# Seven matmuls in each k step of the projections in place of twelve

### What is the reference?

```python
q = x @ wq.T + bq                      # x: layernorm of the input, (96, 1024)
k = x @ wk.T + bk
v = x @ wv.T + bv
q2, k2, v2 = q @ wiq.T + biq, k @ wik.T + bik, v @ wiv.T + biv     # 16 heads of 64
attn = softmax(q2 @ k2.T / 8 + mask)   # mask from the 3168 edges and their types
x = x + (attn @ v2) @ wo.T + bo
# then, with w1 (8, 4096, 1024) and w2 (8, 1024, 4096):
for e in range(8):
    out = out + combine[..., e, None] * (relu(xn @ w1[e].T) @ w2[e].T)
return x + out
```

### What does the change do?

In each k step the weight columns 0 to 511 go to the first bank and 512 to 767 to the second, each for a tile of 64 tokens (0 to 63, two column groups) and a tile of 32 tokens (64 to 95). The last 256 weight columns stay in group 3: after the two wide matmuls of the first bank come those of token tiles 0 and 1, after the two of the second bank that of token tile 2. In all there are seven matmuls in place of twelve; what is computed, where it lands in the banks, and all waits and counts stay.

```diff
--- before.py
+++ after.py
@@ -814,15 +814,14 @@
                     w = slot(gslot(g)).rearrange("p (k n) -> p k n", n=D)
                     for kk in range(GK):
                         k = GK * c + kk
-                        for q in range(THIRDS):
-                            out = a[:, 256 * q:256 * (q + 1)] if q < 2 else b[:, 0:256]
-                            first = k == 0 and q != 1
-                            for j in range(TOKENS):
-                                mm(out[T32 * j:T32 * (j + 1), :], actT[:, k, T32 * j:T32 * (j + 1)],
-                                   w[:, kk, 256 * q:256 * (q + 1)], start=first, stop=(k == KT - 1),
-                                   skip_group_check=True)
-                            last = mm(out[N:P, :], actT[:, k, T32 * q:T32 * (q + 1)], w[:, kk, WIDE:D],
-                                      start=first, stop=(k == KT - 1), skip_group_check=True)
+                        stop = k == KT - 1
+                        for out, lo, hi, groups in ((a, 0, HALF, (0, 1)), (b, HALF, WIDE, (2,))):
+                            for t, n in ((0, 2 * T32), (2 * T32, T32)):
+                                mm(out[t:t + n, 0:hi - lo], actT[:, k, t:t + n], w[:, kk, lo:hi], start=(k == 0),
+                                   stop=stop, skip_group_check=True)
+                            for q in groups:
+                                last = mm(out[N:P, 256 * (q % 2):256 * (q % 2) + 256], actT[:, k, T32 * q:T32 * (q + 1)],
+                                          w[:, kk, WIDE:D], start=(k == 0 and q != 1), stop=stop, skip_group_check=True)
                     last.then_inc(gnn_used, 1)
 
             def to_columns(i):
```

### What does the profiler show before the change?

The page is one execution under the profiler, slowest core; times in us unless marked ns, Lnnn a source line. Parts: engine busy times, 40 slices in busy tenths (PEclk is TensorE's granted clock), DMA queues, the critical chain, the costliest instruction groups (busy, mean ns, idle before and its releaser), DMA issues.

```text
span 704.0 us, 8589 instructions
## 1 busy us (share of the span) xinstructions
PE 447.4 (64%) x3888; PEld 165.1 (23%) x3888; DVE 96.8 (14%) x239; ACT 53.1 (8%) x127; POOL 4.4 (1%) x10
## 2 busy tenths in 40 slices
PE   5999978991566655555456656655465556665565
PEld 2556644230112111121112111211112111211111
DVE  8805734100000000000000000000000000000000
ACT  3123411000000000000000000000000000000001
POOL 2000000000000000000000000000000000000000
PEclk9999996996777778778777777877787777877799
DMA  8999999999999999999999999999999999999996
GB/s 339 428 425 422 428 425 428 426 451 439 418 443 429 432 439 432 428 432 447 428 432 432 439 428 428 439 432 432 428 447 428 433 436 432 425 436 443 411 413 257
DMA packets 10845, 299.06 MB, mean 425 GB/s; under 512 B 1587, under 2 KB 1779, under 8 KB 2244
## 3 DMA queue, kind: packets, MB, share of 16 engines
q1 hardware_dynamic: 10272, 298.49, 98.7%
q10 hardware_dynamic: 518, 0.19, 0.1%
q0 software_dynamic: 32, 0.04, 0.0%
HBM read 298.32 MB, written 0.39 MB: 424 GB/s over the span
## 4 chain that ended last, share of the span: by engine, by line
DMA 58%; PE 37%; DVE 3%; issue 1%; ACT 0%; DVEq 0%
DMA ring<-in_w 54%; PE bank L1049 19%; PE bank L821 9%; DMA ring<-in_w_end 4%; PE bank L1011 3%; PE bank L1035 2%; DMA x_s<-in_x 1%; PE bank L948 1%; PE bank L833 1%; PE bank L840 0%; PE bank L937 0%; DVE stat L497 0%; DVE smx L626 0%; DVE ring L628 0%; DVE ring L636 0%
## 5 line engine op out<-in xcount | busy, mean ns | idle before, releaser
L1011 PE MATMUL bank<-ring,xT 128*32 128x512 f32 x1024 | 144.1, 725 | 104.3 <-DMA ring<-in_w 103.9
L1049 PE MATMUL bank<-ring,qk 128*32 128x512 f32 x960 | 137.1, 722 | 105.6 <-DMA ring<-in_w 104.8
L1011 PEld LDWEIGHTS bank<-ring,xT 128*32 128x32 f32 x1024 | 35.2, 130 | 211.2 <-DMA ring<-in_w 115.9
L1049 PEld LDWEIGHTS bank<-ring,qk 128*32 128x32 f32 x960 | 35.1, 129 | 195.1 <-issue 193.0
L821 PE MATMUL bank<-ring,qk 128*32 128x256 f32 x576 | 42.4, 380 | 0.8 <-DVE qk L650 0.7
L824 PE MATMUL bank<-ring,qk 128*32 128x256 f32 x192 | 42.4, 380 | 0.0
L1035 PE MATMUL bank<-x_s,sc 128*96 128x512 f32 x62 | 34.1, 631 | 12.2 <-DVE x_s L788 11.4
L777 DVE COPY qk<-bank 128x512 f32<-128x512 f32 x14 | 9.7, 692 | 233.3 <-PE bank L1023 233.3
L788 DVE COPY x_s<-bank 128x512 f32<-128x512 f32 x14 | 9.7, 692 | 228.8 <-PE bank L1049 228.8
L821 PE MATMUL bank<-ring,xT 128*32 128x256 f32 x432 | 34.9, 402 | 0.6 <-ACT xT L388 0.6
L458 ACT ACTIVATE qk<-bank 128x512 f32<-128x512 f32 x16 | 9.6, 597 | 337.3 <-PE bank L1011 337.3
(11 more groups left out here) (190 smaller groups left out, 180.4 us busy)
## 6 DMA issues: line engine op xcount, KB each, us to landing
ring<-in_w SPq DMA_DIRECT2D x16, 2048.0 KB, 24.1
ring<-in_gnn_w SPq DMA_DIRECT2D x12, 2048.0 KB, 32.0
ring<-in_w SPq DMA_DIRECT2D x2, 4096.0 KB, 25.5
ring<-in_gnn_w SPq DMA_DIRECT2D x4, 1024.0 KB, 10.6
ring<-in_w SPq DMA_DIRECT2D x4, 1024.0 KB, 21.4
ring<-in_w_end SPq DMA_DIRECT2D x3, 1024.0 KB, 27.1
ring<-in_w_end SPq DMA_DIRECT2D x2, 512.0 KB, 27.2
ring<-in_w SPq DMA_DIRECT2D x26, 29.0
```

What stands on the lines that cost most here:

```text
L1011: last = mm(ps_h[SLOTS * j:SLOTS * (j + 1), :], xg[:, k, :], w[:, HALF * j:HALF * (j + 1)], start=(k == 0), stop=(k == W1C - 1))
L1049: last = mm(ps_y[d][SLOTS * j:SLOTS * (j + 1), :], h_T[:, P * c + SLOTS * j:P * c + SLOTS * (j + 1)], w[:, j, :], start=(c == 0), stop=(c ...
```

### How fast was the old version?

| | before |
|---|---|
| median of three runs | 705.99 us (705.62 to 706.13) |
| the profiled execution | 705.79 us |
| its span | 704.0 us |
| TensorE matmul busy | 447.4 us (64%) |
| TensorE weight loads busy | 165.1 us (23%) |
| VectorE, ScalarE busy | 96.8 us, 53.1 us |
| moved by DMA | 299.06 MB, mean 425 GB/s |
| chain that ended last | DMA 58%, PE 37%, DVE 3%, issue 1% |

### What was predicted before the run?

The prediction took the kernel to be bound by the DMA stream of about 298 MB, in the projections as in the experts. Its sum was 705.99 - 0 = about 705.9 us, range 704.4 to 707.2.

### Faster or slower?

New time over old: 1.1365, so slower.

The changed kernel takes 802.35 us (median of 5 runs, 801.69 to 803.12) against 705.97 us before (median of 5 runs): a ratio of 1.1365, with a 95% interval of 1.1353 to 1.1377, or 96.4 us more. The prediction was 705.9 us, from 704.4 to 707.2.

The account below looks back on a forecast made before the run.

Parts of the forecast that it names:

- bound by the DMA stream in the projections too: Projections, first 101 us: DMA engines full at 427 to 428 GB/s, so the stream of about 298 MB sets the time.
- TensorE's work there is beside the path that sets the end: Projections: TensorE, though busy almost all the time, does not set the kernel's end; its change adds 0 us.
- The sum of the forecast: Whole kernel: 705.99 us before, less 0 for the change, gives about 705.9 us.
- the projections would take 0 to 5 us less on TensorE: Projections: same columns per group, fewer matmuls and weight loads; busy times of 42.4 and 34.9 us shrink by 0 to 5.
- fewer and longer matmuls change little: Projections, each k step: seven matmuls for twelve, each group still streaming three times 256 columns; 0 to 5 us less.
- an earlier end of the projections gains nothing: Start of the experts: TensorE arrives earlier but waits longer for the same loads in a full queue; gain 0 us.
- The strongest way to end slower: Projections: 64-column matmuls do not overlap other groups, k step doubles, kernel near 755 us; slower by over 0.2% given 0.06.
- 77 us of delay: Projections, in the slower case: 512, 512, 256 and 256 columns stream one after another, taking 77 us more.
- 27 us of backlog: Weight queue in the projections: a load lands 32.0 us after issue but needs 4.9 us, so some 27 us stand ahead.

### Why was the prediction wrong?

The prediction was 705.9 us, no change, and the kernel took 802.35 us. The cause is the 64-column tile next to tiles of 32 columns: TensorE does not run the two widths at the same time. With that tile alone split into two of 32 the kernel took 704.41 us.

Point by point:

- **That the kernel is bound by the DMA stream in the projections too, and that TensorE's work there is beside the path that sets the end: true only within 4.9 us.** The DMA engines had a share of 1.00 to 1.01 before, but they lived off loads that were issued early. A load issued at 47.7 us landed 34.6 us later, one at 96.0 us after 20.6 us, and the first that waited for the experts to free a slot, at 119.3 us, after 11.9 us: the queue worked its backlog off faster than TensorE freed slots. The page of the kernel before held a sign of it. Its chain of work that ended last has the projections' matmuls (L821) for 9% of the span:

```profile
DMA ring<-in_w 54%; PE bank L1049 19%; PE bank L821 9%; DMA ring<-in_w_end 4%; PE bank L1011 3%; PE bank L1035 2%; DMA x_s<-in_x 1%; PE bank L948 1%; PE bank L833 1%; PE bank L840 0%; PE bank L937 0%; DVE stat L497 0%; DVE smx L626 0%; DVE ring L628 0%; DVE ring L636 0%
```

  After the change TensorE sets the pace until the experts start, and the weight queue's share of the span fell from 98.7% to 87.6%. The sum of the forecast, 705.99 less nothing, put this term at nothing (and is 706.0 where 705.9 was written, which changes nothing).
- **That the projections would take 0 to 5 us less on TensorE, since each column group streams the same number of columns: this step failed.** It took for granted that the four groups stay side by side. A k step (128 input features of one projection) went from 1.31 to 3.13 us, which over 56 k steps is 102 us, and the experts started 102.25 us later (217.86 against 115.61 us). Of the 1.82 us per step, 1.3 us are the phases streamed one after another, and 0.5 us are four changes of width. With all 64-column matmuls of a chunk of two k steps put ahead of all 32-column ones, which leaves a quarter of the changes, the kernel took 778.72 us: 0.14 us per change. With tiles of 64 columns only, two side by side, in a kernel that leaves out the last 256 weight columns but streams as many columns through each group, the experts started at 115.48 us, as before. So neither the width of 64 nor the 512 weight columns is slow by itself.
- **That fewer and longer matmuls change little as long as each group streams the same columns, and that an earlier end of the projections gains nothing: true where all tiles are 32 wide.** With 512 and 256 weight columns in nine matmuls instead of twelve, and no 64-column tile, the k step took 1.29 us and the experts started 1.0 us earlier. The kernel took 704.41 us, 0.2% under before (ratio 0.9979, 0.9969 to 0.9988), but in the profiles that gain comes from a piece of the experts' loop after 504 us (6.65 us against 8.32 us, at another granted clock), and the loads that landed between 120 and 504 us did so within 0.1 us of those before.
- **The strongest way to end slower, that the 64-column matmul does not overlap with those of the other groups, was the right mechanism, mis-sized: near 755 us by 77 us of delay less 27 us of backlog (705.99 + 77 - 27 is 756).** Ending slower was given a chance of 0.06 because no row spoke for this; no row of the kernel before could, as it had tiles of a single width there. Its delay left out the changes of width (102 us, not 77). Its backlog was read from the projections' own loads, which land 32 us after their issue. Between the last projection and the experts TensorE frees no slot for more than 17 us, and the queue lives off the backlog in any case: the first load behind that gap landed after 11.9 us, and one that meets an empty queue takes 7.0 us, so that 4.9 us were to spare. Then 102.25 less 4.9 is 97.35 us, and the span grew by 97.2 us. That it fits so closely is partly luck: in the middle of the experts' loop the loads landed 98.5 us later than before, the same 1.3 us after 504 us brought that back to 97.2 us, and the medians differ by 96.4 us. Two other delays agree. The kernel before, delayed by 10.3 us through a doubled last projection, lost 5.7 us, where a backlog of 27 us would have made it lose nothing; and the kernel with its matmuls sorted by width started the experts at 193.03 us, 77.4 us later, and lost 72.8 us.

The Trainium skill, TensorEngine Tiling (Array Packing), Key Properties, says that changing the tiling mode, and not just the tile, drains TensorE, and that different tiles can load weights and multiply in parallel. The traces here agree with both: 0.14 us for a change between 64 and 32 columns besides the lost overlap, and tiles of one width side by side at 1.29 to 1.32 us for a k step.

### What carries over to other kernels?

Before merging small matmuls into a wider one, look at what runs beside them: a tile of 64 columns, half of the array's width, still locks out the tiles of 32 columns in the other half. So keep one tile width in a stretch of work. Sorting the work by width saves only the changes of width: here it won back 23.6 of 96.4 us. And take the slack of a prefetch queue where it is lowest, at the end of the longest stretch in which nothing frees a buffer (here 4.9 us), and not where it is large (27 us): DMA engines that are busy all along the span do not say how near the queue comes to running dry. The time from issue to landing of single loads, in order, does.

### What did the runs show of the hardware?

- Matmuls of 64 and of 32 columns in different column groups (float32, 128 rows) do not overlap: in each phase of the changed kernel only one width streams, a k step takes 3.13 us against 1.29 us with 32 columns only, and a change of width costs 0.14 us beyond the streaming.
- Two 64-column tiles with 768 weight columns each take 1.32 us, the same as four 32-column tiles (42.3 against 42.4 us over 32 k steps), so that the time goes by the columns streamed through a group.
- One matmul of 512 columns in three groups runs beside two of 256 columns in the fourth without loss (1.29 us for a k step).
